# mLSTM of 256 tokens computed as two tiles of 128 with a state between them

## The diff under test

Each head's second tile of 128 queries no longer meets the first tile of keys in a 128x128 block. The keys of the first tile are weighted with exp(a - M at token 127) (GpSimd), summed with the values into a 32x33 state per head (TensorE, four heads in one product of 128x132, of which VectorE keeps the four diagonal blocks), and the queries of the second tile are multiplied with the state (TensorE) and scaled with exp(M at token 127 - M) (VectorE) into the tile across. D, the decay, the scores and the weighting shrink from three blocks per head to two, the values from three products per head to two. GpSimd adds across to the raw heads of the second tile in one operation, in the second pair of steps of the next batch's window; in the last window VectorE does so for four heads at a time. The squares and the denominator of the heads move one or two steps later.

```diff
@@ -146,14 +146,17 @@
         veps, rstd = sb("veps", [P, TPB]), sb("rstd", [P, TPB])
 
         xT_hi, xT_lo, cT_hi, cT_lo = ((a, sb(n + "1", [P, EC, S], F32R)) for n, a in zip(turned, even))
-        f_pre, i_pre, l_abs, log_f, F, a_row, M_row, resid1 = (
-            sb(n, [NH, S]) for n in ("f_pre", "i_pre", "l_abs", "log_f", "F_cum", "a_row", "M_row", "resid1"))
+        f_pre, i_pre, l_abs, log_f = (sb(n, [NH, S]) for n in ("f_pre", "i_pre", "l_abs", "log_f"))
+        F, a_row, resid1, M_row = l_abs, i_pre, log_f, f_pre
         mid = sb("mid", [NH, S], BF16)
         aT, e_norm = sb("aT", [P, 2, TPB, NH]), core.e_norm
-        D = sb("D", [P, ND, 7, P])
+        D = sb("D", [P, ND, 4, P])
+        xT_last = sb("xT_last", [P, 2, EC, P])
+        key_weighted, state, across = sb("key_weighted", [P, E]), sb("state", [P, 2, 4 * VW]), sb("across", [P, NH, VW])
+        own_head, two_scales = sb("own_head", [P, 4, VW]), sb("two_scales", [P, 2, TPB, NH])
 
         def head_blocks(j, i):
-            return D[:, j % ND, 4 * i:4 * i + 3, :].rearrange("p k n -> p (k n)")
+            return D[:, j % ND, 2 * i:2 * i + 2, :].rearrange("p k n -> p (k n)")
 
         h_raw = core.h_raw
         h_n = core.h_n
...
@@ -399,7 +404,10 @@
                     dve.wait_ge(s["small_tr"], b)
                 dve.tensor_copy(w["stack"][0:NH, :], a_row[:])
                 dve.scalar_tensor_tensor(out=w["stack"][32:32 + NH, :], in0=M_row[:], scalar=-1.0, in1=F[:], op0=ALU.mult,
-                                         op1=ALU.subtract).then_inc(s["stack_rdy"], 1)
+                                         op1=ALU.subtract)
+                dve.tensor_scalar(w["stack"][64:64 + NH, 0:P], a_row[:, 0:P], M_row[:, P - 1:P], None, ALU.subtract)
+                dve.tensor_scalar(w["stack"][64:64 + NH, P:S], M_row[:, P:S], M_row[:, P - 1:P], -1.0, ALU.subtract, ALU.mult
+                                  ).then_inc(s["stack_rdy"], 1)
...
@@ -422,8 +430,35 @@
                     dve.wait_ge(s["S_mm"], NJ * b + j + 1)
                     dve.wait_ge(s["D_msk"], NJ * b + j + 1)
                 d = head_blocks(j, i)
-                dve.scalar_tensor_tensor(out=d, in0=psS[i][:, 0:BLK], scalar=DH ** -0.5, in1=d,
+                dve.scalar_tensor_tensor(out=d, in0=psS[i][:, 0:S], scalar=DH ** -0.5, in1=d,
                                          op0=ALU.mult, op1=ALU.mult).then_inc(s["C_rdy"], 1)
+
+            def state_own(b, p, m):
+
+                dve.wait_ge(s["st_mm"], 2 * b + m + 1)
+                wait_count(dve, s["across_mm"], 2 * b + m)
+                if b == 0 and m == 0:
+                    dve.wait_ge(s["own_made"], 3)
+                dve.tensor_tensor(state[:], psX[p][:, 0:8 * VW].rearrange("p (g n) -> p g n", g=2),
+                                  own_head[:].rearrange("p h d -> p (h d)").unsqueeze(1).to_broadcast([P, 2, 4 * VW]), ALU.mult
+                                  ).then_inc(s["st_ev"], 1)
+
+            def across_scale(b, p, m):
+
+                hs = slice(8 * m, 8 * m + 8)
+                dve.wait_ge(s["across_mm"], 2 * b + m + 1)
+                dve.wait_ge(s["two_rdy"], b + 1)
+                wait_count(dve, s["h_ev1"], 4 * b)
+                dve.tensor_tensor(across[:, hs, :], psX[1 - p][:, 0:8 * VW].rearrange("p (h d) -> p h d", h=8),
+                                  two_scales[:, p, 1, hs].unsqueeze(2).to_broadcast([P, 8, VW]), ALU.mult).then_inc(s["across_ev"], 1)
+
+            def h_sum(b, p, g):
+
+                hs = slice(4 * g, 4 * g + 4)
+                dve.wait_ge(s["h_ev"], 4 * b + hs.stop // 4)
+                dve.wait_ge(s["across_ev"], 2 * b + 1 + (hs.stop > 8))
+                h = h_raw[:, p, 1, hs, :]
+                dve.tensor_tensor(h, h, across[:, hs, :], ALU.add).then_inc(s["h_ev1"], 1)
...
@@ -486,11 +522,18 @@
                 n, q = b + 1, 1 - p
                 for k in range(NH):
                     weighted(b, k // 2, k % 2)
+                    if k == 5:
+                        state_own(b, p, 0)
+                    if k == 7:
+                        across_scale(b, p, 0)
+                        state_own(b, p, 1)
+                    if k == 9:
+                        across_scale(b, p, 1)
                     if nxt and 1 <= k <= 4:
                         lo_part(n, q, k - 1)
                     if k == 1:
                         key_stats(b)
-                    if prev and k == 3:
+                    if prev and k == 5:
                         head_den(b - 1, q)
...
@@ -532,9 +575,11 @@
                             rows.centre(dve, k // 7)
                         if k in (6, 10):
                             rows.scale(first_ch, k // 10)
-                        if k in (9, 12):
-                            dve.wait_ge(s["h_ev"], 4 * b + k // 3 - 2)
-                            rows.head_variance(dve, k // 3 - 3)
+                        if k in (8, 11, 15):
+                            h_sum(b, p, (8, 11, 15).index(k))
+                        if k in (10, 13):
+                            dve.wait_ge(s["h_ev1"], 4 * b + k // 4 - 1)
+                            rows.head_variance(dve, k // 4 - 2)
...
@@ -590,8 +635,10 @@
             all_windows(window)
             rows.head_finish(dve, 1)
             dve.wait_ge(s["h_ev"], 4 * B - 1)
+            dve.wait_ge(s["h_ev1"], 4 * B - 1)
             rows.head_variance(dve, 2)
             rows.head_finish(dve, 2)
+            h_sum(B - 1, (B - 1) % 2, 3)
...
@@ -611,6 +658,22 @@
                 pool.tensor_tensor(kf, k_raw[:].rearrange("p t n d -> p (t n) d"),
                                    k_rs[:].unsqueeze(2).to_broadcast([P, TPB * NKV, HD]), ALU.mult).then_inc(s["k_hat"], 1)
 
+            def h_sum(b, p):
+
+                pool.wait_ge(s["h_ev"], 4 * (b + 1))
+                pool.wait_ge(s["across_ev"], 2 * (b + 1))
+                h = h_raw[:, p, 1, :, :]
+                pool.tensor_tensor(h, h, across[:], ALU.add).then_inc(s["h_ev1"], 4)
+
+            def keys_weighted(b, p):
+
+                pool.wait_ge(s["two_rdy"], b + 1)
+                pool.wait_ge(s[f"ctx_in{p}"], 16 * (b // 2 + 1))
+                wait_count(pool, s["st_mm"], 2 * b)
+                pool.tensor_tensor(key_weighted[:].rearrange("p (h d) -> p h d", h=NH),
+                                   ctx_in[:, p, 0, :].rearrange("p (h d) -> p h d", h=NH),
+                                   two_scales[:, p, 0, :].unsqueeze(2).to_broadcast([P, NH, DH]), ALU.mult).then_inc(s["key_w"], 1)
...
@@ -640,7 +703,7 @@
 
                 pool.wait_ge(s["D_rdy"], NJ * b + j + 1)
                 fence(pool, s["pool_fence"])
-                d = D[:, j % ND, 0::2, :]
+                d = D[:, j % ND, :, :]
                 pool.affine_select(out=d, in_=d, compare_op=ALU.is_ge, fill=0.0, base=0, pattern=[[0, 4], [1, P]],
                                    channel_multiplier=-1).then_inc(s["D_msk"], 1)
...
@@ -653,8 +716,12 @@
                         causal(b, j + 1)
                     elif nxt:
                         causal(n, 0)
+                    if j == 0:
+                        keys_weighted(b, p)
                     if b >= 2 and j == 0:
                         head_add(b - 2)
+                    if prev and j == 1:
+                        h_sum(b - 1, q)
                     if j == 1:
                         key_power(b)
...
             causal(0, 0)
+            pool.memset(own_head[:], DH ** -0.5).then_inc(s["own_made"], 1)
+            pool.wait_ge(s["own_made"], 1)
+            pool.affine_select(out=own_head[:], in_=own_head[:], compare_op=ALU.is_ge, fill=0.0, base=0,
+                               pattern=[[-DH, 4], [0, VW]], channel_multiplier=1).then_inc(s["own_made"], 1)
+            pool.wait_ge(s["own_made"], 2)
+            pool.affine_select(out=own_head[:], in_=own_head[:], compare_op=ALU.is_ge, fill=0.0, base=DH - 1,
+                               pattern=[[DH, 4], [0, VW]], channel_multiplier=-1).then_inc(s["own_made"], 1)
...
@@ -708,6 +782,10 @@
                 act.wait_ge(s["tr"], 4 * b + f + 1)
                 hi = xT_hi if f < 2 else cT_hi
                 j = f % 2
+                if f == 1:
+                    wait_count(act, s["across_mm"], 2 * (b - 1))
+                    act.activation(xT_last[:, p], psX[(1 - p + f) % 2][:].rearrange("p (c n) -> p c n", c=EC), ACT.Copy
+                                   ).then_inc(s["x_last"], 1)
                 act.activation(hi[p][:, :, j * P:(j + 1) * P], psX[(1 - p + f) % 2][:].rearrange("p (c n) -> p c n", c=EC),
                                ACT.Copy).then_inc(s["hi"], 1)
...
@@ -760,6 +839,9 @@
                 act.wait_ge(s["small_tr"], b + 1)
                 v = psX[1 - p][:, 0:2 * P].rearrange("p (t n) -> p t n", t=TPB)
                 act.activation(aT[:, p, :, :], v[:, :, 0:NH], ACT.Copy).then_inc(s["small_used"], 1)
+                if b >= 2:
+                    act.wait_ge(s["across_ev"], 2 * (b - 1))
```

(75 more changed lines are left out.)

## The program it belongs to

```python
x = x + tanh(g_xattn[0]) * mlstm(layernorm(x), ctx, ctx, Wi, bi, Wf, bf, ln_scale)     # the change acts here
x = x + tanh(g_ffn[0]) * bitlinear_ffn(layernorm(x), w1, w2, w3)
x = x + tanh(g_xattn[1]) * cross_attention(layernorm(x), ctx, ...)
x = x + tanh(g_ffn[1]) * bit_plane_linear(layernorm(x), ...)

# mlstm, per batch and head, s = 256, dh = 32
log_f = jax.nn.log_sigmoid(fg)
log_f_cum = cumsum(log_f)
log_D = tril(log_f_cum[t] - log_f_cum[s]) + ig[s]           # -inf above the diagonal
max_log_D = jnp.max(log_D, axis=-1, keepdims=True)
D = jnp.exp(log_D - max_log_D)
qk = jnp.einsum('bhsd,bhtd->bhst', qh, kh) / jnp.sqrt(dh)
C = qk * D
normalizer = jnp.maximum(jnp.abs(C.sum(-1, keepdims=True)), jnp.exp(-max_log_D))
h = jnp.einsum('bhst,bhtd->bhsd', C / (normalizer + EPS), vh)
# then each head is centred, scaled to unit variance and multiplied with ln_scale
```

## The kernel as it stood

| | us |
|---|---|
| median of three runs | 1236.1 (1232.54 to 1236.11) |
| the profiled execution | 1230.55 |
| its span in the trace | 1228.8 |
| busy over the span: TensorE / VectorE / ScalarE / GpSimd | 1176.7 / 912.6 / 760.3 / 630.5 |

### One profiled run, no edit

How to read it: one execution, slowest core, us unless ns; L and a number is a source line. 1 busy time by engine, 2 the same in 40 slices (tenths; PEclk the granted TensorE clock), 3 DMA queues, 4 the chain that set the end, 5 groups by cost and what they waited for, 6 DMA issues and landing times.

```text
span 1228.8 us, 21976 instructions
## 1 busy us (share of the span) xinstructions
PE 1176.7 (96%) x7141; PEld 936.3 (76%) x7141; DVE 912.6 (74%) x1846; ACT 760.3 (62%) x1769; POOL 630.5 (51%) x617
## 2 busy tenths in 40 slices
PE   4999999999979999989999999999999999999998
PEld 3788888888734444468888888888888888888886
DVE  7678888878778889898776676676666766766753
ACT  4787777776378888876654564455545545545541
POOL 5224788988678987453434433444334334333431
PEclk9999999999999999999999999999999999999999
DMA  5675445343855775533110010101100100101000
GB/s 169 235 231 170 125 160 189 129 137 108 169 121 146 204 216 115 137 107 107 39 39 26 24 39 30 38 21 34 41 27 26 38 21 26 38 30 39 1 18 17
DMA packets 117703, 110.19 MB, mean 90 GB/s; under 512 B 67456, under 2 KB 82304, under 8 KB 117376
## 3 DMA queue, kind: packets, MB, share of 16 engines
q1 hardware_dynamic: 117632, 109.30, 30.3%
HBM read 70.48 MB, written 24.12 MB: 77 GB/s over the span
## 4 chain that ended last, share of the span: by engine, by line
PE 58%; POOL 7%; DVE 3%; issue 2%; ACT 2%; DMA 1%; POOLq 0%; ACTq 0%; DVEq 0%
PE bank L2353 45%; PE bank L2398 5%; PE bank L2379 2%; PE bank L1659 2%; POOL f_xc L1277 1%; PE bank L1311 1%; PE bank L1307 1%; POOL planes L1522 1%; POOL planes L1525 1%; DMA f_hT<-f_hq 1%; PE bank L2436 1%; PE bank L2362 1%; ACT pr L2248 0%; POOL f_r L1515 0%; DVE f_h L1433 0%
## 5 line engine op out<-in xcount | busy, mean ns | idle before, releaser
L2248 ACT ACTIVATE pr<-bank,s_nbias,q_scale 128x256 f32<-128x256 f32 x256 | 141.2, 561 | 133.1 <-DVE s_nbias L1960 132.4
L2148 POOL TENSOR_TENSOR pr<-pr,p_rden 128x512 f32<-128x512 f32 x64 | 99.0, 1547 | 191.4 <-DVE p_rden L1964 191.4
L2137 POOL TENSOR_TENSOR q_sq<-q_raw 128x512 f32<-128x512 f32 x64 | 68.5, 1071 | 149.8 <-ACT q_raw L2236 149.8
L1972 DVE TENSOR_TENSOR pT_lo<-bank,pT_hi 128x512 fp32r<-128x512 f32 x128 | 82.6, 686 | 62.7 <-ACT pT_hi L2257 62.7
L425 DVE SCALAR_TENSOR_TENSOR D<-bank,D 128x384 f32<-128x384 f32 x128 | 70.6, 553 | 46.5 <-PE bank L1007 38.1
L2353 PE MATMUL bank<-wo_hi,oT_hi 128*128 128x512 f32 x256 | 103.4, 404 | 0.0
L2353 PE MATMUL bank<-pool_r,a_xT_hi 128*128 128x512 f32 x256 | 100.9, 394 | 0.0
L2236 ACT ACTIVATE q_raw<-bank 128x512 f32<-128x512 f32 x64 | 38.3, 599 | 100.7 <-PE bank L2353 100.5
L2353 PE MATMUL bank<-wo_hi,oT_lo 128*128 128x512 f32 x256 | 100.2, 391 | 0.0
L2144 POOL TENSOR_TENSOR q_scale<-q_me,neg_half 128x4 f32<-128x4 f32 x64 | 65.1, 1017 | 68.3 <-DVE q_me L1943 68.3
L2353 PE MATMUL bank<-wo_lo,oT_hi 128*128 128x512 f32 x256 | 99.8, 390 | 0.0
(11 more groups left out here) (330 smaller groups left out, 3742.2 us busy)
## 6 DMA issues: line engine op xcount, KB each, us to landing
w_stage<-in_L_ffn_w SPq DMA_DIRECT2D x48, 512.0 KB, 4.0
w_int_scratch<-w_stage_int SPq DMA_DIRECT2D x24, 256.0 KB, 2.3
x_res<-in_x SPq DMA_DIRECT2D x8, 512.0 KB, 6.2
ctx_in<-in_ctx SPq DMA_DIRECT2D x8, 512.0 KB, 5.6
kT_scratch<-kT_out SPq DMA_DIRECT2D x8, 512.0 KB, 3.4
v_scratch<-v_out SPq DMA_DIRECT2D x8, 512.0 KB, 4.5
planes<-in_L_ffn_pweight SPq DMA_DIRECT2D x16, 256.0 KB, 3.4
planes<-in_L_ffn_nweight SPq DMA_DIRECT2D x16, 256.0 KB, 3.9
```

Of the source, the lines that this page charges most:

```text
L1972: dve.tensor_tensor(pT_lo[:, j, :], psP[j][:], pT_hi[:, j, :].bitcast(F32), ALU.subtract).then_inc(s["p_lo"], 1)
L2137: pool.tensor_tensor(q_sq[:], q_raw[:], q_raw[:], ALU.mult).then_inc(s["q_sq"], 1)
L2148: pool.tensor_tensor(pr[:, GH // 2:], pr[:, GH // 2:], rden[:, GH // 2:].unsqueeze(2).to_broadcast([P, GH // 2, S]), ALU.mult).then_inc(s[ ...
L2248: last = act.activation(pr[:, h, :], psS[h // 2][:, (h % 2) * S:(h % 2 + 1) * S], ACT.Exp, bias=nbias[:, h:h + 1], scale=q_scale[:, p, h:h ...
```

## A guess before measuring

TensorE, busy 49.5 of 50 us, was taken as the bound. Its 20 us gain was cut to 10 us for GpSimd's load, less 3 us at the last batch: 7 us in all, 1229 us, between 1214 and 1243.

## Measured

New time over old: 1.036, so slower.

The changed kernel takes 1280.9 us (1271.3 to 1282.6, four runs) beside 1234.4 us for the kernel before: ratio 1.036, 95% interval 1.031 to 1.042. It is 46 us slower, where 7 us faster was forecast (the forecast of 1229 us starts from 1236.1 us, the median of the first three runs of the kernel before; 1234.4 us is that of four).

What follows compares the result with a forecast made beforehand.

Steps and rivals of the forecast that it cites:

- the terms of TensorE: TensorE per batch: 3.5 us saved on value products, 0.8 on scores, 1.8 added by eight f32 products; 2.5 us left.
- that VectorE comes out even: VectorE (with ScalarE): shorter decay and weighting pay for the new scalings and copies, about no net change.
- the whole forecast gain: Whole kernel: 10 us kept over eight batches, less 3 us at the last batch, 7 us in all.
- GpSimd as the danger by its load: GpSimd, five weight-chunk batches: 2.5 us added, reaching 33 of about 34 us; only 0.5 us a batch kept there.
- the other side: Slower case: late masks stall 3 us in five batches, wide f32 products cost twice, about 1242 us; chance of slower 0.23.
- the 20 us gained by TensorE: TensorE over eight batches: 2.5 us a batch saved, if nothing else ends last.
- the 3 us of the last batch: Last batch: its head results come later, a loss of 3 us.

## Looking back

### Why the prediction was wrong

The prediction was 1229 us, 7 us faster, in a range of 1214 to 1243; the kernel takes 1280.9 us, 46 us slower than the 1234.4 us before.

**The main cause.** In each of six batches, GpSimd's product of the scaled heads with ln_scale (128x1024, 2.51 us) runs at the same time as VectorE's work on the gate rows of the next batch and holds one operation up: in four batches it is a cast of 16x256, which takes 2.32 us where it took 0.28. TensorE, which needs those rows, idles 2.6 us, and its granted clock then falls to 0.50, 1.2 GHz, for some 10 us. Both halves were tested. Without that product the changed kernel took 1233.0 us, 48 us less, while the same removal from the kernel before changed nothing beyond the measurement (1231.3 us). With the idle time filled by 2.81 us of useless matmuls, the cast as slow as ever, the clock stayed at 1.00 through the middle batches and the changed kernel took 1247.7 us, 33 of the 46 us less. And the kernel before, with only that product moved ahead of a mask and so into the rows, took 1281 to 1310 us.

A batch tells the same, as an estimate from one trace each: 36.7 us before, 44.4 us in the changed kernel, 39.5 us with the idle time filled, 37.6 us without the product. Of the 7.7 us more, 4.9 are the clock, 1.9 the hold-up itself, and 0.9 are there without either.

The Trainium skill, SBUF — State Buffer, section "Who interferes with whom", says that VectorE and GpSimd share one pair of ports, that a VectorE copy, cast or tensor_scalar in a two-port mode waits for the whole of a GpSimd instruction that came first, and that a VectorE instruction with two SBUF inputs contends with a GpSimd instruction that reads SBUF. The trace agrees for the product: the cast began 0.33 us after it and ended 0.14 us after it. It doesn't agree for every GpSimd instruction: a clip of a weight chunk that began 1.08 us into a weight conversion of 2.78 us took its usual 0.68 us in the kernel before, and there the measurement decides.

The Trainium skill, TensorE: Matmul & The Clock Gate, section "HAM oscillation — how this bites in real kernels", describes a kernel whose TensorE waits for data in every step of a loop and is throttled again in every step. The trace agrees in kind, with 2.6 us of idle time in each batch (and 1.4 us in the kernel before with the product moved) ahead of the falls.

**Why it came with this change.** The product's place in GpSimd's program is the same. In the kernel before, the mask ahead of it waited until 214.80 us for the decay from ScalarE, which follows TensorE, and the rows were written by then (the last row operation ended at 214.55, the product began at 215.40; the same order holds in all six batches). The change shortens TensorE's steps: TensorE makes that pair's decay 2.0 us ahead of VectorE's first row operation instead of 0.3 us. The mask no longer waits in four of the six batches and waits 0.5 and 0.9 us in the other two, and the product behind it lands on the rows. This order of events is read from the traces; that the place of the product is enough was tested, by the kernel before with the product moved.

**Right: the terms of TensorE.** One value product less per head and eight f32 products of 132 columns at 0.22 us were forecast, and the new products take 0.22 us each. Only the scores were over-rated: 0.1 us a pair was forecast for a third fewer columns, 0.03 us was measured (0.84 to 0.81 us). TensorE's own work falls by an estimated 1.9 us a batch instead of 2.5.

**Wrong: that VectorE comes out even, and so lets the gain through.** The prediction set VectorE's added work off against shorter weightings. By their own lengths these do cancel: two copies of the state and two scalings at 0.42 us and two stack rows at 0.28 and 0.27 us are 2.2 us a batch, and sixteen weightings at 0.42 instead of 0.56 us give 2.2 us back. But where the rows are made VectorE was nearly full already, busy for 19.18 of 20 us in the kernel before and for 19.19 in the changed one, part of it as hold-up. A TensorE that gets there sooner waits. Without the product that holds the rows up, VectorE was still busy for 45.0 of 50 us instead of 43.6, about 33.8 instead of 32.0 us a batch (an estimate from these shares and the batches of 37.6 and 36.7 us), because instructions that the change doesn't touch became longer too, as the scaling of the values, 1.72 instead of 1.22 us in the middle batches. TensorE waited 9.6 us for VectorE from 90 to 300 us there. This is the first step that failed. It would have taken the whole forecast gain by itself: with the collision away and the clock whole in most batches, the changed kernel took 1233.0 us, the same as before within 0.3%.

**Wrong: GpSimd as the danger by its load.** The prediction had GpSimd's new work (1.4 us for the sum, 1.07 us for the weighted keys; measured 1.31 and 1.05 us) fill it up and make the masks late. GpSimd is busy for 34.8 of 50 us in the changed kernel, and VectorE's waits for masks from 90 to 300 us fell from 7.7 us to none. At the faster pace of the kernel with the idle time filled they were 3.6 us. Without the sum the kernel took 1280.2 us, the same. GpSimd mattered by which of its instructions ran beside VectorE's, not by how long it was busy.

**Wrong: the other side was priced without the clock.** The forecast's case for slower was 3 us of stalls in each of five batches and wide products at twice the cost, 1242 us. Its own terms give more: 1236.1 - 20 + 15 + 14 + 3 = 1248 us, with the 20 us gained by TensorE, the stalls, eight times 1.8 us and the 3 us of the last batch. That is still 33 us too low, as it took an idle microsecond of TensorE for a microsecond. Here 2.6 us of idle time cost 44.4 - 39.5 = 4.9 us a batch more, through the clock.

What stays open: which wait exactly tips the clock. Waits of 0.6 and 0.9 us went without a fall in most batches of the run without the product, 1.4 us brought falls in most batches of the kernel before with the product moved, but not in all (a granted clock of 1.00 from 210 to 260 us). Why the scaling of the values became longer is open too. With all work kept, one other place of the product was tried, behind the rows: it then held up a clip of a weight chunk (2.63 us), TensorE idled 2.0 us, and the kernel took 1270.3 us. A place where it meets no such VectorE operation was not tried.

### What to carry to other kernels

Here TensorE was full and VectorE nearly so in the same stretch (20.00 and 19.18 of 20 us). Shortening TensorE's work bought nothing there and created idle time, and the idle time cost more in clock than in itself (4.9 and 1.9 us a batch). So look at such a stretch, not at the average, and see what the second engine does in it. Any change of pace also shifts which GpSimd and VectorE instructions overlap; look for short VectorE casts and two-input operations on the critical path that stand next to long GpSimd tensor operations, and see what keeps them apart now. Look also for instructions that take far more than their shortest time and end with a GpSimd one: the first row operation, 1.76 instead of 0.27 us, stood in the trace before the change. If only a wait on a third engine keeps two instructions apart, the order is luck; here a lead of TensorE that grew by 1.7 us was enough to lose it.

### What the runs showed of the hardware beyond expectation

- A VectorE cast of 16x256, 0.28 us alone, took 2.32 us beside a GpSimd product of two 128x1024 operands; a tensor_scalar clip of 128x1024, 0.68 us alone, took 2.63 us; a 16x256 operation with two SBUF inputs, 0.41 us alone, took 2.56 us. All three ended within 0.6 us after the GpSimd product.
- A VectorE clip of 128x1024 that began 1.08 us into a GpSimd weight conversion of 2.78 us took 0.68 us, its usual time.
- Idle times of 1.4 to 2.6 us in a TensorE that was otherwise busy were mostly followed by some 10 us or more at 1.2 GHz, and filling the idle time with matmuls whose results are thrown away made the kernel 33 us faster.
- Moving one GpSimd instruction ahead of one other made the kernel before 48 to 77 us slower.
- Score products of 32 rows cost 0.81 us for 12 with 128 columns each, and 0.84 us when half of them had 256.
